# A transformer layer on eight cores: four Wq slots instead of two, Wo loads split in three, first layer norms regrouped

**Profiler page.** The page is one execution under the profiler, slowest core; times in us unless marked ns, Lnnn a source line. Parts: engine busy times, 40 slices in busy tenths (PEclk is TensorE's granted clock), DMA queues, the critical chain, the costliest instruction groups (busy, mean ns, idle before and its releaser), DMA issues.

```text
span 2847.9 us, 27331 instructions; the slowest of 8 cores (2777.0 to 2847.9 us)
## 1 busy us (share of the span) xinstructions
PE 2287.9 (80%) x10624; PEld 941.9 (33%) x10624; DVE 804.3 (28%) x923; ACT 680.6 (24%) x714; POOL 222.6 (8%) x234
## 2 busy tenths in 40 slices
PE   1663867888888883871998998999989999899896
PEld 0321323222222221331443443444434444344342
DVE  5425234122222221247023051140320502305017
ACT  1101000778888881002110101101001011010110
POOL 0010010000000000010111101101011011110100
PEclk9976978889989896985999999999999999999998
DMA  8186460000000007344765838839478295672942
GB/s 169 60 74 103 45 72 17 8 13 17 16 16 16 16 16 123 96 78 70 64 55 76 74 29 105 73 47 90 41 92 79 29 105 53 87 69 23 111 38 118
DMA packets 366124, 176.73 MB, mean 62 GB/s; under 512 B 342928, under 2 KB 347152, under 8 KB 361648
## 3 DMA queue, kind: packets, MB, share of 16 engines
q0 software_dynamic: 345696, 130.04, 43.3%
q1 hardware_dynamic: 20304, 44.95, 4.7%
HBM read 296.33 MB, written 8.65 MB: 107 GB/s over the span
## 4 chain that ended last, share of the span: by engine, by line
PE 74%; DMA 11%; DVE 9%; issue 4%; ACT 1%; DVEq 0%; SPq 0%; ACTq 0%; POOLq 0%
PE PS_C L204 21%; PE PS_A L204 21%; PE PS_B L204 18%; PE PS_D L204 10%; DMA arena<-uwt 5%; DVE st L245 4%; DMA arena<-wq 4%; DVE arena L245 3%; DVE rrow L245 1%; PE PS_D L215 1%; DMA arena<-xt 1%; ACT arena L232 1%; DMA rseg<-scr_r 1%; PE PS_B L200 1%; PE PS_A L200 1%
## 5 line engine op out<-in xcount | busy, mean ns | idle before, releaser
L204 PE MATMUL PS_A<-arena 128*128 128x512 bf16 (+1 forms) x2763 | 721.9, 409 | 195.1 <-DVE arena L245 73.4
L204 PE MATMUL PS_C<-arena 128*128 128x512 bf16 (+1 forms) x2380 | 675.1, 399 | 100.8 <-DVE rrow L245 81.1
L204 PE MATMUL PS_B<-arena 128*128 128x512 bf16 (+1 forms) x2519 | 605.7, 383 | 3.1 <-ACT arena L232 2.0
L204 PEld LDWEIGHTS PS_A<-arena 128*128 128x128 bf16 (+1 forms) x2763 | 283.2, 103 | 635.3 <-issue 373.2
L204 PEld LDWEIGHTS PS_B<-arena 128*128 128x128 bf16 (+1 forms) x2519 | 246.1, 98 | 361.9 <-issue 87.0
L245 DVE TENSOR_TENSOR arena<-arena 128x1024 bf16<-128x1024 bf16 (+2 forms) x112 | 85.6, 764 | 944.1 <-ACT arena L232 942.4
L204 PE MATMUL PS_D<-arena 128*128 128x512 bf16 (+1 forms) x1258 | 327.1, 384 | 1.4 <-ACT arena L232 1.4
L204 PEld LDWEIGHTS PS_C<-arena 128*128 128x128 bf16 (+1 forms) x2380 | 178.7, 104 | 348.7 <-issue 236.9
L232 ACT ACTIVATE arena<-PS_A,gs2b 128x1024 bf16<-128x1024 f32 x64 | 71.3, 1114 | 889.5 <-PE PS_A L200 889.5
L215 PE MATMUL PS_D<-identb,arena 128*128 128x128 bf16 x336 | 41.9, 306 | 231.7 <-DVE arena L245 231.7
L232 ACT ACTIVATE arena<-PS_A 128x1024 bf16<-128x1024 f32 x171 | 184.9, 1082 | 97.3 <-PE PS_A L200 97.3
(11 more groups left out here) (51 smaller groups left out, 1037.5 us busy)
## 6 DMA issues: line engine op xcount, KB each, us to landing
arena<-gwt POOLq DMA_DIRECT2D x64, 512.0 KB, 8.5
arena<-uwt POOLq DMA_DIRECT2D x64, 512.0 KB, 8.4
arena<-dwt POOLq DMA_DIRECT2D x64, 512.0 KB, 18.3
arena<-xt SPq DMA_DIRECT2D x24, 1024.0 KB, 5.6
arena<-wq POOLq DMA_DIRECT2D x32, 512.0 KB, 8.0
arena<-scr_r SPq DMA_DIRECT2D x64, 128.0 KB
arena<-wo POOLq DMA_DIRECT2D x4, 2048.0 KB, 31.4
out<-arena SPq DMA_DIRECT2D x8, 1024.0 KB, 4.1
```

Source lines behind the costliest of these rows:

```text
L204: e.matmul(o, ll, rr, start=a, stop=b, tile_position=t))
```

**Old kernel.**

- time, median of 3 runs: 2862.38 us (2858.75 to 2981.08)
- profiled execution: 2849.5 us
- its span, slowest core (core 3): 2847.9 us
- spans of all cores: 2777.0 to 2847.9 us
- PE / DVE / ACT / POOL busy: 80% / 28% / 24% / 8%
- share of the chain that ended last: PE / DMA / DVE: 74% / 11% / 9%
- of it, DMA arena<-wq: 4%
- block 0's K and V, then Q: 106 to 139, 139 to 244 us
- block 1's Q: 312 to 414 us
- attention's last unit done on PE, first matmul with Wo: 1097, 1148 us

**Reference program.**

```python
x = x + attn(layernorm(x))   # softmax(q k^T / 8) v, then @ Wo + bo; q, k, v = xn @ W + b
x = x + ffn(layernorm(x))    # (silu(xn @ Wg.T) * (xn @ Wu.T)) @ Wd.T
# Wg, Wu, Wd = (integer weights - 128) * scale
```

**Change tried.** Wq gets four slots of 4 KB per partition in place of two, with a semaphore each, and chunk m+4 is asked for when chunk m is done. The scratch of the squares, the output bias and the residual tiles move to other offsets. Of Wo's 16 row chunks, 0 to 2 are loaded at the end of stage A, 3 to 10 after attention unit 30 and 11 to 15 after unit 31; PE waits for each part where it first needs it. In block 0 four norms are put ahead of the first transposes. The first feed-forward weights wait for the last residual addition too.

```diff
-O_XSQ = 146 * KB
-O_WQB = 154 * KB
+O_XSQ = 182 * KB
+O_WQB = 146 * KB
...
-O_BOB = 170 * KB
+O_BOB = 182 * KB
...
         def WOB(dc):
-            return bfv(O_WOB + dc * 4 * KB, D)
+            if dc < 3:
+                return bfv(170 * KB + dc * 4 * KB, D)
+            if dc < 11:
+                return bfv(O_WOB + (dc - 3) * 4 * KB, D)
+            return bfv(130 * KB + (dc - 11) * 4 * KB, D)
...
         def XRb(par):
-            return f32v(O_XR if par == 0 else 178 * KB, D)
+            return f32v((150 if par == 0 else 158) * KB, D)
...
         def prefetch_wq(blk, mi, war_pe):
             g_wait(PE, war_pe)
-            wd_wq[(blk, mi)] = ("WQ%d" % (mi % 2), g_dma(
-                "WQ%d" % (mi % 2),
-                WQB(mi % 2).rearrange("p (c n) -> p c n", c=16),
+            wd_wq[(blk, mi)] = ("WQ%d" % (mi % 4), g_dma(
+                "WQ%d" % (mi % 4),
+                WQB(mi % 4).rearrange("p (c n) -> p c n", c=16),
                 wq[:, mi * P:(mi + 1) * P].rearrange("(c p) n -> p c n", p=P)))
 
-        prefetch_wq(0, 0, 0)
-        prefetch_wq(0, 1, 0)
+        for _m in range(4):
+            prefetch_wq(0, _m, 0)
...
-                        mm(ph, WQB(miq % 2)[:, ci * P:(ci + 1) * P],
+                        mm(ph, WQB(miq % 4)[:, ci * P:(ci + 1) * P],
                            HTB(hpar, ci), start=(ci == 0), stop=(ci == 15),
                            inc=(ci == 15))
                     pe_q[(blk, miq)] = C['pe']
-                    nb, nm = (blk, miq + 2) if miq + 2 < 16 \
-                        else (blk + 1, miq + 2 - 16)
+                    nb, nm = (blk, miq + 4) if miq + 4 < 16 \
+                        else (blk + 1, miq + 4 - 16)
...
-        for g in range(8):
+        for g in range(4):
             ln_compute(g)
+        for g in range(4):
+            tr_tile(g)
+            ln_compute(g + 4)
+        for g in range(4, 8):
             tr_tile(g)
         qkv_block(0)
...
+        g_wait(PE, pe_end_A)
+        g_wait(DVE, dve_end_A)
+        wd_wo_early = g_dma(
+            "WWO", WOB_span(0, 3).rearrange("p (c n) -> p c n", c=3),
+            wo[0:384, :].rearrange("(c p) n -> p c n", p=P))
...
+        g_wait(PE, pe_ctx[30])
+        wd_wo_mid = g_dma(
+            "WWO2", WOB_span(3, 8).rearrange("p (c n) -> p c n", c=8),
+            wo[384:1408, :].rearrange("(c p) n -> p c n", p=P))
+        g_wait(PE, pe_ctx[31])
+        wd_wo_late = g_dma(
+            "WWO3", WOB_span(11, 5).rearrange("p (c n) -> p c n", c=5),
+            wo[1408:2048, :].rearrange("(c p) n -> p c n", p=P))
...
-        g_wait(PE, pe_ctx[30])
-        for g4 in range(2):
-            wd_wo = g_dma(
-                "WWO", WOB_grp(g4).rearrange("p (c n) -> p c n", c=4),
-                wo[g4 * 512:(g4 + 1) * 512, :].rearrange("(c p) n -> p c n",
-                                                         p=P))
-        g_wait(PE, pe_ctx[31])
-        for g4 in range(2, 4):
...
             if tm == 0:
-                t_wait("WWO", wd_wo)
+                t_wait("WWO", wd_wo_early)
...
+                if tm == 0 and dc == 3:
+                    t_wait("WWO2", wd_wo_mid)
+                if tm == 0 and dc == 11:
+                    t_wait("WWO3", wd_wo_late)
...
         y_wait(DVE, dve_x2[7])
+        y_wait(PE, pe_wo[7])
         xd_dsb = y_dma("XDC", DSB, dsb_d[:])
...
             if ic < 2:
                 g_wait(PE, pe_wo[7])
+                g_wait(DVE, dve_x2[7])
```

More of the change, by code:

```diff
@@ L136, in build_program @@
         SEM = {}
-        for _s in ["XDC", "XD0", "XD1", "XDR", "WKV", "WQ0", "WQ1",
-                   "WWO", "WG0", "WG1", "WDT", "PE", "ACT", "DVE", "OD"]:
+        for _s in ["XDC", "XD0", "XD1", "XDR", "WKV", "WQ0", "WQ1", "WQ2", "WQ3",
+                   "WWO", "WWO2", "WWO3", "WG0", "WG1", "WDT", "PE", "ACT", "DVE",
+                   "OD"]:
             SEM[_s] = ctx.enter_context(nc.semaphore(_s))
@@ L279, in build_program, with WQB @@
         XSQ2 = f32v(O_XSQ2, D)
-        def WQB(par):
-            return bfv(O_WQB + par * 4 * KB, D)
+        def WQB(sl4):
+            return bfv(O_WQB + sl4 * 4 * KB, D)
         WKB = bfv(O_WKB, II)
@@ L290, in WOB, with WOB_span @@
         def WOB(dc):
-            return bfv(O_WOB + dc * 4 * KB, D)
-        def WOB_grp(g4):
-            return vb[:, (O_WOB + g4 * 16 * KB) // 2:
-                      (O_WOB + g4 * 16 * KB) // 2 + 4 * D]
+            if dc < 3:
[3 more added lines that the diff above has]
+            return bfv(130 * KB + (dc - 11) * 4 * KB, D)
+        def WOB_span(dc0, ndc):
+            a = WOB(dc0)
+            return vb[:, a.offset: a.offset + ndc * D]
         def DT(sl):
@@ L667, in build_program @@
             return _finish(nc, EL)
-        g_wait(PE, pe_ctx[30])
-        for g4 in range(2):
-            wd_wo = g_dma(
-                "WWO", WOB_grp(g4).rearrange("p (c n) -> p c n", c=4),
-                wo[g4 * 512:(g4 + 1) * 512, :].rearrange("(c p) n -> p c n",
-                                                         p=P))
-        g_wait(PE, pe_ctx[31])
-        for g4 in range(2, 4):
[L677 to L680, removed]
+        pass
         y_wait(PE, pe_end_A)
```

**Predicted.** The prediction took PE's waits for Wq loads in Q, and the reduced clock, as the bound. Terms 30 + 24 + 9 + 3 = 66 us, shaded to 60, gave 2802 us, range 2775 to 2838 us.

**After the run.** The edit saved 2.9% of the run time.

| | before | changed |
|---|---|---|
| median | 2862.11 us (10 runs) | 2781.94 us (9 runs) |
| ratio, 95% interval | | 0.9709 (0.9673 to 0.9746) |
| slowest core's span, profiled | 2847.9 us | 2774.6 us |
| mean of the eight spans | 2817.1 us | 2738.5 us |
| median time of a Wq load from issue to landing, slowest core | 8.0 us | 13.4 us |

The medians are of all runs, the ratio leaves out those in which the cores of a die ran at a lower clock. The kernel is 2.9% faster; the forecast was 2802 us, in a range of 2775 to 2838 us.

A forecast was written before the change was run, and what follows sets the result against it.

The forecast's parts named there:

- The main cause: In Q, PE waits for Wq loads, two chunks taking 13.8 us; with four slots the loads queue back to back.
- The cost of a load: Block 0's Q: each load costs 5.4 us of DMA, perhaps 5.7 us by the clock; 74 instead of 105 us.
- Block 1: Block 1's Q, about 100 us: slightly quicker before than block 0's, so 24 us less.
- The shading for eight cores: Whole kernel: gain shaded from 66 to 60 us, as more loads in flight may each be slower.
- The way to the other side: All of Q at half clock saves 18 and 12 us; gain about 29 us, about 2833 us; within 2% 0.42.
- Ahead of Wo: Gap before Wo, 51 us: with 13/16 of Wo left, slowed steps fall to about 2 us each; 9 us less.
- The first norms: Block 0's norms: DVE stops waiting for four tiles' transposes, but two more Wq loads compete with x tiles; 3 us less.
- The Q terms: Q of both blocks: 30 us less in block 0 and 24 us less in block 1.

The follow-up runs named there:

- the filler: Kernel before, two slots kept, with 14 useless matmuls on PE before each even Q chunk from 2 on: 2828.49 us against 2848.45 us, ratio 0.9910.

**Why the prediction was right, and where its terms were off.**

**The main cause was named.** The forecast said that in Q, PE waits for a load that it can ask for only two chunks ahead, and that four slots take this wait away. With the four slots as the only change the kernel took 2769.87 us against 2848.45 us (ratio 0.9755); the full change with only the slots put back to two took 2836.66 us against the same 2848.45 us (ratio 0.9975, interval 0.9948 to 1.0002, not to be told from one). Q of the two blocks together fell from 200.9 to 126.5 us (mean of cores), 74 of the 79 us by which the mean span fell.

**Two causes work inside it.** With two slots a load of 6.8 us is asked for 3.5 us of work ahead. On core 3, PE stands idle for about 4.1 us, and the chunk behind the gap then runs at the 1.2 GHz level (0.54 granted, 6.0 us for 15 matmuls instead of 3.4 us), which in turn asks for the next load later. In the mean of the cores, PE's own time in the chunks behind the first fell from 66.3 to 55.2 us in block 0 and from 67.2 to 54.0 us in block 1, 24 us in both: that is the clock. The time in which PE had no work fell from 36.0 to 9.7 us and from 31.9 to 8.1 us, 50 us in both: that is the waits for loads. An experiment parts the two: with 14 useless matmuls in front of every second chunk, two slots as before, PE's own time fell by the same 24 us, the waits, useless matmuls counted in, by 5 us, and the kernel took 2828.49 us against 2848.45 us. So the 45 us that four slots gain beyond that come from loads that overlap. The Trainium skill, TensorE: Matmul & The Clock Gate, section HAM oscillation — how this bites in real kernels, describes the same thing: a wait for a transfer before each tile lets the clock fall, and each tile then starts cold. The trace of before agrees, with 0.54 behind such a gap and 1.00 on the chunk after, only that the wait stands before every second chunk here.

**The cost of a load was mis-sized.** The forecast took the DMA packets' own time, 78% of 16 engines over 105 us, as a cost of 5.4 us that each of 15 loads must have (the quotient is 5.5), and let the clock stretch it to 5.7 us: 30 us less in block 0. Measured were 37.3 us less, with a chunk every 4.36 us in the steady part of core 3 and every 4.6 us in the mean of the cores (4.1 us with the four slots as the only change). The packets' time was right and did not change: a share of 1.31 over 64 us is 84 us, against 82 us before, for the same number of bytes, and a packet took 46 ns on average instead of 45 ns. What failed is the step from there to a limit. Packets of several loads ran on an engine at the same time, so that the share went above one, and 0.78 did not mean that 22% was all there was left. What bounds the rate at four slots no run shows; with three slots a steady chunk took 5.0 us in block 0 and 4.6 us in block 1, with four 4.6 and 4.3 us (mean of cores). The clock stretched little: in block 0's Q the granted clock was 1.00 on the slowest core and 0.91 to 1.00 over the eight cores.

**Block 1.** The forecast counted 24 us, less than for block 0, because block 1 was slightly quicker before. It gained 37.1 us, as much as block 0 (98.6 to 61.5 us): it was 3.7 us quicker than block 0 before and 3.5 us quicker after, so the discount had no ground.

**The shading for eight cores** took off 6 us, as more loads in flight might each be slower. Each was slower, 13.4 us from issue to landing instead of 8.0 us (medians), but the rate rose: the 15 chunks of Q behind the first went from 6.8 us to 4.3 us each (102.3 / 15 and 65.0 / 15). With loads queued ahead, their latency was not what was paid here. The way to the other side, all of Q at half clock, did not happen: in block 0 on core 3 the gaps shrank to 0.5 to 1.6 us in the steady part, and behind those the clock stayed; on the other cores one to three of 15 chunks ran slow. The 18 us that this way was said to save in block 0 don't follow from the forecast's own sum either: 12 x 6.3 + 2 + 3.5 makes 81 us, which is 24 us less than 105 us.

**Ahead of Wo** 9 us were forecast and 7.5 us measured (49.7 to 42.2 us). The forecast's reason was that less of Wo is left to load beside the small transfers of the last unit's sums. The trace of core 3 bears it out: with 13/16 of Wo left, its last part landed 34.5 us after unit 31 instead of 44.0 us, and the two slowed transfers took 2.87 and 3.14 us instead of 5.27 and 7.87 us (forecast: 2 each). With the four slots as the only change the gap stayed at 49.6 us. Whether less to load or its other division into loads does it was not tried apart.

**The first norms** were forecast at 3 us and gave 4.8 us up to block 0's first K matmul (105.7 to 100.9 us, mean of cores). On core 3, DVE's waits for transposes fell from 12.0 to 1.8 us, but waits for x tiles on DVE and ACT rose from 9.2 to 26.9 us in all. The forecast had held back for two more Wq loads that compete with the x tiles. They cost little: with the regrouped norms and only two slots the first K matmul came at 99.5 us, 1.4 us sooner, and with four slots in the old order at 105.1 us, no later than before. With the two slots the waits for x tiles were 20.7 us already, so that most of them come with the regrouped norms.

**What was not forecast: 9 us given back.** From the first matmul with Wo to the end the mean grew from 1670.2 to 1679.6 us. The waits of PE for the up weights in the feed-forward block account for most: 30.2 us before and 37.7 us after (mean of cores). They lie at the starts of the groups, and in every kernel a core either has three to five short ones or seven or eight long ones. Two cores of the changed kernel, core 3 and core 1, waits of PE from 1200 us on:

```profile
PE PS_A L205 <- DMA arena<-uwt: 61.0, 8, 13.2
```

```profile
PE PS_A L205 <- DMA arena<-uwt: 13.4, 5, 5.4
```

The slowest core was always one with long waits (54.1 us before, 61.0 us after). Of the profiled cores four had them before and five after. The same stretch came to 1670.0 us in the change with two slots, 1673.4 us with the filler, 1676.1 us with four slots alone and 1678.7 us with three slots. With one profile each and cores up to 60 us apart here, whether a faster first stage causes this or chance does is left open.

The sum was thus 66 us, shaded to 60, against 80 us between the medians. The Q terms were 20 us short (54 forecast, 74 measured) and the shading took off 6 us more; the 9 us given back in the feed-forward part, which the forecast did not have, hid about a third of that.

**What to carry to other kernels.**

Where PE waits for each load and then runs slow, count the gap twice: once for the wait and once for the clock behind it; a third slot took most of both here (58 of 71 us of Q), a fourth a little more (13 us). Don't read a busy DMA share as the distance to a limit: look at how many loads are in flight and how long each takes, and expect the rate to rise as long as the queue runs empty between them. When a change has several parts, undo one alone and do one alone: here the one part carried it, and the rest came to 0.25% (interval 0 to 0.5%).

**What the runs showed of the hardware that was not expected.**

- The profile's DMA share goes above one: 1.31 over 64 us of Q at 116 GB/s, against 0.78 at 71 GB/s. Share per GB/s stayed alike for this kind of load (0.0113 and 0.0110), and so did the mean time of a packet (46 and 45 ns): the share sums the packets' times, also of those that run at once.
- A Wq load of 512 KB (written, and read as f32) took 6.8 us, alone for its first 3.6 us and with one other load in flight behind that. The Trainium skill, DMA: Bandwidth & Descriptors, section Anatomy of one DMA — SWDGE (gpsimd) path, gives about 2.0 us plus the bytes at 436 GB/s, which would be an estimate of 3.2 us. The measurement decides; this load's rows are 256 bytes each as written, and no run here tells whether that, the change of type on the way or the eight cores reading at once makes the difference.
- 196 matmuls of no use made the kernel 20 us faster (2828.49 against 2848.45 us), and Q of both blocks 29 us shorter, 24 us of it by the granted clock (0.93 to 1.00 over 139 to 190 us, 0.77 in Q of core 3 before).
